# Scores of 8-wide heads on 32-row tiles of the array instead of a masked query tile, and the last attention by pairs of heads

### Which function is being tuned?

```python
def _mha(q_in, kv_in, ...):              # block 2: twice, HD = 8
    q = (q_in @ wq.T + bq).reshape(b, -1, HEADS, HD).transpose(0, 2, 1, 3)
    k = (kv_in @ wk.T + bk).reshape(b, -1, HEADS, HD).transpose(0, 2, 1, 3)
    v = (kv_in @ wv.T + bv).reshape(b, -1, HEADS, HD).transpose(0, 2, 1, 3)
    scores = jnp.einsum('bhqd,bhkd->bhqk', q, k) * HD ** (-0.5)
    p = jax.nn.softmax(scores, axis=-1)
    o = jnp.einsum('bhqk,bhkd->bhqd', p, v)
    return o.transpose(0, 2, 1, 3).reshape(b, -1, WIDTH) @ wo.T + bo
...
q = _rotate((xn @ wq).reshape(B, T_dec, 16, 8), cos, sin)      # block 3
k, v = (encoder_out @ wkv) ...                                 # k rotated too
q = q / jnp.maximum(jnp.linalg.norm(q, axis=-1, keepdims=True), 1e-12)
k = k / jnp.maximum(jnp.linalg.norm(k, axis=-1, keepdims=True), 1e-12)
attn = jax.nn.softmax(jnp.einsum('bqhd,bkhd->bhqk', q, k) * sqrt(8.0), axis=-1)
out = jnp.einsum('bhqk,bkhd->bqhd', attn, v).reshape(B, T_dec, 128)
return x + out @ wout
```

### What was edited?

The masked tile is replaced by a tile `q_t` of all queries, turned, without zeros. A scores product takes only the 32 rows of its head from the keys and from the queries. The four copies of 32 partitions become one of 128, on both engines, and the memset of the masked tile and the waits on it go. In `l3` the unit is no longer a head with all 512 keys but a pair of heads with half of the keys: the two heads' products alternate between two banks, one exponential reads both, and the outputs of a quad follow key block by key block, two units behind the scores. The lists of idle products stay.

```diff
--- before.py
+++ after.py
@@ -61,7 +61,7 @@
         self.group = 2 if self.turned else 4
         self.kb = keys // P
         self.per_head = keys // S
-        self.units = H * self.per_head
+        self.units = H if self.direct else H * self.per_head
         self.groups = H // self.group
         self.slots = min(2 * self.group, PROBS_SLOTS)
         self.rows = P // self.group
@@ -101,6 +101,11 @@
     def unit(self, v):
         return v // (4 * self.per_head), v // 4 % self.per_head, v % 4
+
+    def pair(self, j):
+
+        g, half, pp = j // 4, j // 2 % 2, j % 2
+        return g, half, 4 * g + 2 * pp
     def readers(self):
@@ -360,12 +365,11 @@
         ident = part["ident"]
         rope_cos, rope_sin = blocks(part["rope_cos"], TB), blocks(part["rope_sin"], TB)
         minus_half = sb("minus_half", [P, H])
-        m2_masks = sb("m2_and_query_masks", [P, H * S], F32R)
-        m_hi = [sb("m1_hi", [P, H * D], F32R), m2_masks[:, 0:H * C]]
-        m_lo = [sb("m1_lo", [P, H * D], F32R), m2_masks[:, H * C:2 * H * C]]
+        m_hi = [sb("m1_hi", [P, H * D], F32R), sb("m2_hi", [P, H * C], F32R)]
+        m_lo = [sb("m1_lo", [P, H * D], F32R), sb("m2_lo", [P, H * C], F32R)]
         k2_t, k3_t = blocks(m_hi[0][:, :], QUADS), blocks(m_lo[0][:, :], QUADS)
         m_hi, m_lo = [[m[:, :].rearrange("p (h n) -> p h n", h=H) for m in half] for half in (m_hi, m_lo)]
-        q_mask = m2_masks[:, :].rearrange("p (h q) -> p h q", h=H)
+        q_t = sb("queries_t", [P, QUADS, S], F32R)
         split, raw = {}, {}
         for name, rows, cols in (("wv1", D, INNER), ("wv2", C, INNER), ("wtext", D, D),
                                  ("waudio", C, D), ("wsa", D, 3 * D), ("wcaq", D, D), ("wcakv", C + 1, 2 * D),
@@ -517,6 +521,10 @@
                 for _ in range(IDLE_PRODUCTS.get(key, 0)):
                     nc.tensor.matmul(SC[2][:, :], split["wtext"][0][:, :], split["wv1"][0][:, 0:512], start=True, stop=True)
+
+            def rows_of_head(h):
+
+                return slice(32 * (h % 4), 32 * (h % 4) + 32)
             def block_of(pair, k):
                 cols = slice(k * P, (k + 1) * P)
...
@@ -850,11 +858,11 @@
                 h, part, s = u // ph.per_head, u % ph.per_head, ph.s
                 n = ph.scores_of(("max", u))
                 bank_free(SCORES_READ, n - 3)
-                wait_masked(ph, h)
+                wait_queries(ph, h)
                 bank = SC[n % 3]
                 for k, qb in enumerate(range(QB) if ph.per_head == 1 else (part,)):
-                    last = nc.tensor.matmul(bank[:, k * S:k * S + ph.keys], q_mask[:, h, qb * P:(qb + 1) * P],
-                                            keys_t[ph.name][:, h // 4, 0:ph.keys], start=True, stop=True)
+                    last = nc.tensor.matmul(bank[:, k * S:k * S + ph.keys], q_t[rows_of_head(h), h // 4, qb * P:(qb + 1) * P],
+                                            keys_t[ph.name][rows_of_head(h), h // 4, 0:ph.keys], start=True, stop=True)
                 last.then_inc(sem["attention_scores"], 1)
             def turn_shifted(ph, g):
@@ -876,8 +884,9 @@
                 pe.wait_ge(sem["attention_turned_shift"], ph.at("turned_shift", g + 1))
                 for k in range(2):
                     kb = 2 * half + k
-                    last = nc.tensor.matmul(PT[n % 2][:, k * S:(k + 1) * S], keys_t[ph.name][:, g, kb * P:(kb + 1) * P],
-                                            q_mask[:, 4 * g + i, :], start=True, stop=True)
+                    last = nc.tensor.matmul(PT[n % 2][:, k * S:(k + 1) * S],
+                                            keys_t[ph.name][rows_of_head(i), g, kb * P:(kb + 1) * P],
+                                            q_t[rows_of_head(i), g, :], start=True, stop=True)
                 last.then_inc(sem["attention_shifted"], 1)
             def half_outputs(ph, w):
@@ -909,23 +918,41 @@
                                           (right[0][:, :], right[1][:, :]))
                 last.then_inc(sem["attention_scores"], 1)
-            def head_scores(ph, h):
-
-                if h >= 2:
-                    pe.wait_ge(sem["attention_exp"], ph.at("exp", h - 1))
-                elif h == 0:
+            def pair_scores(ph, j):
+
+                if j >= 2:
+                    pe.wait_ge(sem["attention_exp"], ph.at("exp", j - 1))
+                elif j == 0:
                     for n in range(1, 4):
                         bank_free(SCORES_READ, ph.at("scores", 0) - n)
                 else:
                     for n in range(1, 3):
                         bank_free(TURNED_READ, ph.at("turned_banks", 0) - n)
                     bank_free(SCORES_READ, ph.at("scores", 0) - 1)
-                wait_masked(ph, h)
-                pair = (SC_PAIR, PT_PAIR)[h % 2]
-                for kb in range(TB):
-                    last = nc.tensor.matmul(pair[:, kb * S:(kb + 1) * S], keys_t["l3"][:, h // 4, kb * P:(kb + 1) * P],
-                                            q_mask[:, h, :], start=True, stop=True)
+                g, half, first = ph.pair(j)
+                wait_queries(ph, first)
+                pair = (SC_PAIR, PT_PAIR)[j % 2]
+                for k in range(2):
+                    kb = 2 * half + k
+                    for i in range(2):
+                        rows = rows_of_head(first + i)
+                        last = nc.tensor.matmul(pair[:, (2 * i + k) * S:(2 * i + k + 1) * S],
+                                                keys_t["l3"][rows, g, kb * P:(kb + 1) * P],
+                                                q_t[rows, g, :], start=True, stop=True)
                 last.then_inc(sem["attention_scores"], 1)
+
+            def pair_outputs(ph, part):
+
+                g, kb = part // TB, part % TB
+                pe.wait_ge(sem["attention_exp"], ph.at("exp", 4 * g + 2 * (kb // 2) + 2))
+                if kb == 0 and ph.at("out_scaled", g) > 0:
+                    pe.wait_ge(sem["attention_out_scaled"], ph.at("out_scaled", g))
+                for i in range(4):
+                    h = 4 * g + i
+                    last = nc.tensor.matmul(O[32 * i:32 * i + E2 + 1, 0:S], v_heads["l3"][:, kb, h, :],
+                                            probs_t[:, h % ph.slots, kb, :], start=(kb == 0), stop=(kb == TB - 1))
+                if kb == TB - 1:
+                    last.then_inc(sem["attention_heads"], 1)
             def turn_probs(ph, u):
...
@@ -996,15 +1013,16 @@
                     half_outputs(ph, ph.units // 4 - 1)
                     return
                 if ph.direct:
-                    head_scores(ph, 0)
+                    pair_scores(ph, 0)
                     yield
-                    for u in range(ph.units):
-                        if u % 2 == 0 and u // 2 + 1 < H:
-                            head_scores(ph, u // 2 + 1)
-                        if u % 2 == 0 and u // 2 >= ph.group:
-                            head_outputs(ph, u // 2 // ph.group - 1, [u // 2 % ph.group])
+                    for j in range(ph.units):
+                        if j + 1 < ph.units:
+                            pair_scores(ph, j + 1)
+                        if j >= 2:
+                            pair_outputs(ph, j - 2)
                         yield
-                    head_outputs(ph, ph.groups - 1)
+                    for part in range(ph.units - 2, ph.units):
+                        pair_outputs(ph, part)
                     return
                 if ph.t_rows:
                     queries_times_m(ph, 0)
@@ -1085,21 +1103,12 @@
                 act.wait_ge(sem[filled(key)], FILL[key])
                 copy(keys_turned(KEYS_FOR[chain], r, kb_count), keys_in_bank(kb_count, bank_of(key))).then_inc(sem[bank_read(key)], 1)
-            def masked(chain, s, r, bank):
-
-                for i in range(4):
-                    rows = slice(32 * i, 32 * i + 32)
-                    out = q_mask.rearrange("p (g i) q -> p g i q", i=4)[rows, 2 * r:2 * r + 2, i, :]
-                    last = copy(out, bank[rows, :].rearrange("p (g q) -> p g q", g=2))
-                last.then_inc(sem[bank_read((chain, s, f"qt{r}"))], 1)
-
             def turned_queries(chain, s):
                 yield "qt0"
                 key = chain, s, "qt0"
-                act.wait_ge(sem["masks_clear"], 1)
                 act.wait_ge(sem[filled(key)], FILL[key])
-                masked(chain, s, 0, bank_of(key))
+                copy(q_t[:, 0:2, :], bank_of(key)[:, :].rearrange("p (g q) -> p g q", g=2)).then_inc(sem[bank_read(key)], 1)
             def heads_turned(chain, s):
                 yield "nat_t"
@@ -1290,10 +1299,7 @@
             def shifted_turned(ph, g):
                 n = ph.scores_of(("turn", g))
                 act.wait_ge(sem["attention_scores"], n + 1)
-                for i in range(4):
-                    rows = slice(32 * i, 32 * i + 32)
-                    last = copy(q_mask[rows, 4 * g + i, :], SC[n % 3][rows, 0:S])
```

(58 more changed lines are left out.)

### Where does the old version spend its time?

How to read it: one execution, slowest core, us unless ns; L and a number is a source line. 1 busy time by engine, 2 the same in 40 slices (tenths; PEclk the granted TensorE clock), 3 DMA queues, 4 the chain that set the end, 5 groups by cost and what they waited for, 6 DMA issues and landing times.

```text
span 347.0 us, 5245 instructions; the slowest of 8 cores (339.8 to 347.0 us)
## 1 busy us (share of the span) xinstructions
PE 299.7 (86%) x1914; PEld 223.3 (64%) x1914; DVE 183.4 (53%) x424; ACT 171.4 (49%) x390; POOL 28.3 (8%) x50
## 2 busy tenths in 40 slices
PE   1778889989899999999967987978979978999994
PEld 0658677766777777687755765845737534677542
DVE  0545977626677657624555668723498711345002
ACT  0525676623566666617112543681317763336880
POOL 1100680002000000001120100000000000010000
PEclk9998999999999999999967999599987996999999
DMA  7992000000000000000000000000000000000000
GB/s 153 307 328 86 2 0 2 2 0 0 2 1 2 1 2 0 3 2 0 0 0 2 1 1 0 2 0 2 0 0 3 0 2 0 2 1 0 2 0 17
DMA packets 2459, 8.04 MB, mean 23 GB/s; under 512 B 705, under 2 KB 1442, under 8 KB 2050
## 3 DMA queue, kind: packets, MB, share of 16 engines
q1 hardware_dynamic: 2434, 7.70, 7.5%
HBM read 7.57 MB, written 0.13 MB: 22 GB/s over the span
## 4 chain that ended last, share of the span: by engine, by line
PE 67%; DVE 16%; ACT 7%; issue 4%; DMA 3%; POOL 1%; SPq 0%; DVEq 0%; POOLq 0%; ACTq 0%
PE scores L519 9%; PE heads_out L960 8%; PE turned L509 6%; DVE nmax L1802 4%; PE turned L879 4%; PE chain_bank L580 4%; PE heads_out L893 3%; PE scores L856 3%; PE scores L467 3%; PE scores L468 3%; PE scores L469 3%; DMA values<-fold_dram 3%; ACT m_and_query_masks L1038 2%; PE chain_bank L509 2%; DVE xhat L1422 2%
## 5 line engine op out<-in xcount | busy, mean ns | idle before, releaser
L1802 DVE TENSOR_REDUCE nmax<-scores 128x1 f32<-128x512 f32 (+1 forms) x96 | 63.7, 684 | 14.0 <-PE scores L856 9.5
L519 PE MATMUL scores<-wv_hi,wtext_hi 128*128 128x512 f32 x210 | 55.7, 410 | 0.0
L519 PEld LDWEIGHTS scores<-wv_hi,wtext_hi 128*128 128x128 f32 x210 | 39.0, 195 | 7.2
L1286 ACT ACTIVATE probs<-scores,nmax 128x256 f32<-128x256 f32 (+1 forms) x64 | 36.6, 577 | 3.6 <-DVE nmax L1802 3.6
L1306 ACT ACTIVATE probs_t<-turned 128x512 f32<-128x512 f32 x48 | 26.4, 596 | 11.9 <-PE turned L879 10.9
L509 PE MATMUL turned<-first,probs 128*128 128x128 f32 x192 | 29.1, 274 | 0.7 <-ACT probs L1286 0.5
L1920 POOL TENSOR_TENSOR rstd<-var_eps,minus_half 128x2 f32<-128x2 f32 (+1 forms) x10 | 7.3, 732 | 244.5 <-DVE var_eps L1415 235.3
L509 PEld LDWEIGHTS turned<-first,probs 128*128 128x128 f32 x192 | 23.1, 141 | 5.8 <-ACT probs L1286 1.7
L1844 DVE COPY out_t<-heads_out 128x256 f32<-128x256 f32 x12 | 5.1, 423 | 40.4 <-PE heads_out L893 21.1
L960 PE MATMUL heads_out<-probs_t,values 128*64 128x256 f32 x192 | 24.3, 387 | 2.3 <-issue 2.3
L1038 ACT ACTIVATE m_and_query_masks<-scores 32x256 fp32r<-32x256 f32 x32 | 12.0, 375 | 16.4 <-PE scores L509 16.1
(11 more groups left out here) (298 smaller groups left out, 596.3 us busy)
## 6 DMA issues: line engine op xcount, KB each, us to landing
kept<-kept_dram SPq DMA_DIRECT2D x1, 1536.0 KB, 25.1
values<-fold_dram SPq DMA_DIRECT2D x1, 1024.0 KB, 8.7
kept<-kept_dram SPq DMA_DIRECT2D x1, 1024.0 KB, 17.1
rows<-rows_dram SPq DMA_DIRECT2D x1, 960.0 KB, 13.2
keys<-fold_dram SPq DMA_DIRECT2D x1, 896.0 KB, 14.7
keys<-late_dram SPq DMA_DIRECT2D x1, 528.0 KB, 12.2
values<-wv_dram SPq DMA_DIRECT2D x1, 512.0 KB, 10.3
keys<-late_dram SPq DMA_DIRECT2D x1, 384.0 KB, 17.6
```

Source lines behind the costliest of these rows:

```text
L519: nc.tensor.matmul(SC[2][:, :], split["wtext"][0][:, :], split["wv1"][0][:, 0:512], start=True, stop=True)
L1286: last = nc.scalar.activation(out, src, ACT.Exp, bias=nmax[:, h * QB + qb:h * QB + qb + 1], accum_out=sums[:, qb, h:h + 1])
L1802: nc.vector.tensor_reduce(out, src, AX.X, ALU.max, negate=True).then_inc(sem["attention_max"], 1)
```

### What were the times without the change?

| what | value |
|---|---|
| three runs | 348.62, 352.04, 374.3 us (median 352.04) |
| span of the profiled execution, slowest core | 347.0 us (cores 339.8 to 347.0) |
| TensorE busy | 299.7 us, 86% |
| VectorE busy | 183.4 us, 53% |
| ScalarE busy | 171.4 us, 49% |
| GpSimd busy | 28.3 us, 8% |
| mean granted TensorE clock, slowest core | 0.945 |

### What did the forecast say?

Copies at query hand-overs, where the array stands still, and TensorE in the last attention were taken as the bounds. Gains of 2.0, 4.0, 0.5, 2.4 and 0.6 us, together 9.5, from about 351 us gave 341.5 us, range 335 to 350.

### Faster or slower?

Slower: a run takes 3.1% more time than it did.

The changed kernel is slower: 359.57 us (median of five runs, 356.92 to 360.85) against 349.32 us, ratio 1.031 with a 95% interval of 1.028 to 1.035. The medians take in every run, while the ratios leave out those in which the cores of one die took over 1% longer at a lower clock, as in the profiled execution (median 353.3 against 348.5 us). In it the mean granted clock is lower on all eight cores than on any core before: 0.856 to 0.883, against 0.945 to 0.979.

A forecast was written before the change was run, and what follows sets the result against it.

The forecast's parts named there:

- The way to slower: All three attentions: quarter-row products keep the clock low, last attention loses 12 us, other two some 4 us; 358 us, chance 0.09.
- Two heads' scores overlap, and a step falls from 1.22 to 1.02 us: Last attention: scores in different rows and banks overlap, leaving ScalarE's exponentials to set the step; 2.4 us over twelve steps.
- One copy over 128 partitions takes as long as one of the four: Query hand-overs: copy cost goes by free size, so one copy replaces four of 687 ns on VectorE or 375 ns on ScalarE.
- The price of the hand-overs, 6.5 us in all: Query hand-overs, three copies fewer each: first 2.0 us, shift hand-overs of second and third attention 4.0 us, remaining two 0.5 us.
- Clearing the mask tile on GpSimd was off the path: Memset of the masked query tile: held nothing up, so removing it was counted as no gain.
- The order by pairs and its shorter end, 0.6 us: End of last attention: the group of 32 output products, 1.95 us, becomes 16, 1.0 us less, of which 0.6 us counted.

### Why was the prediction wrong?

It forecast 341.5 us, faster; the measured time is 359.6 us.

- **The main cause: the 32-row products kept TensorE's clock down, and the sum had no term for it.** On the slowest core the granted clock in the three attentions (`self2`, `cross2` and `l3`) fell from 0.80, 0.84 and 1.00 to 0.54, 0.54 and 0.61, that is, at 1.2 GHz nearly all the time in the first two and most of it in the last. With all 128 rows in every scores product, which leaves the masking out, and nothing else changed, the new kernel took 332.8 us, ratio 0.956, instead of 359.6 us; the reverse, 32 rows put alone into the kernel before, took 373.7 us, ratio 1.075. So the narrow products cost 1.031 - 0.956 = 0.075 of 349 us, about 26 us, in the changed kernel. The clock fell in the kernel before as well, in the first of the three, but came back after 10.2 us; with 32 rows it stayed down for the 25.2 us that were left. Sixteen idle 128-row products put between them in the last attention brought its clock from 0.61 back to 1.00 and its time from 25.9 to 22.9 us. Whether they do it by filling the array or by filling TensorE's waits stays open, and so does why three of the eight cores kept 1.00 through the last attention without them.
- **The way to slower was named, and given too little weight.** The prediction had products on a quarter of the rows keep the clock at the lower level, with 358 us, and gave "slower" 0.09. The mechanism was right, and the time nearly so by two errors that cancel. The loss was put at 16 us (12 in the last attention, 4 in the other two) and was about 26 us; but it came on top of 332.8 us and not of 341.5 us. Against the kernel with 128 rows the last attention lost 5.2 us (25.9 against 20.7 us), the first two 5.5 and 11.0 us, and the serial stretches behind these two, which start at the low clock, 1.1 and 1.5 us. Where the heads' products do not overlap, with 32 rows put alone into the kernel before, the last attention lost 11.1 us (32.7 against 21.6 us), close to the forecast 12.
- **"Two heads' scores overlap, and a step falls from 1.22 to 1.02 us": right at full clock, lost at the low one.** While the clock held, a step took 0.98 us: four scores products 0.43 us instead of 0.67 us. On the three cores where it held to the end the last attention took 18.0 us instead of 21.6 us. At the low clock a step took 1.70 us, and TensorE set the pace again, the output products alone taking 0.97 us instead of 0.55 us. On the slowest core the 2.4 us of this term turned into a loss of 4.3 us.
- **"One copy over 128 partitions takes as long as one of the four": right.** 384 ns against 375 ns on ScalarE, 691 ns against 687 ns on VectorE.
- **The price of the hand-overs, 6.5 us in all: right for the copies, with nothing for the clock.** With 128 rows in every product, splitting the single copies into four again raised the time from 332.8 to 343.3 us, 10.5 us. Between cores at the same clock the four copies cost 6.5 us: 2.1 us ahead of the first of the three attentions, 1.6 us in it, 2.1 us in the second and 0.7 us elsewhere. The rest, about 4 us, is put down to the lower clock, 0.75 instead of 0.92 in the first attention on the slowest core.
- **"Clearing the mask tile on GpSimd was off the path": wrong.** The memset of 3.51 us held up two VectorE operations of a norm (3.68 us instead of 0.60 us), and TensorE behind them. From that norm's `rstd` to the next one's took 19.3 us with the memset and 15.9 us without it on cores at full clock, and 22.4 and 17.4 us on the slowest cores, where the clock fell in between. The queue of GpSimd had slack; the engine beside it had not.
- **The order by pairs and its shorter end, 0.6 us: right.** Alone it took the last attention from 21.6 to 20.8 us, ratio 0.998 (0.994 to 1.002) for the whole.

In ratios, from kernel to kernel: pairs -0.002, no memset and no masked tile -0.014, single copies -0.028, 32 rows +0.075. Their sum is +0.031 because each is the difference of two neighbouring measurements, so it proves nothing by itself. The second of these also takes the zeros out of the tile, which was not tried by itself, but cores at the same clock take the same with the zeros and without them (22.97 and 22.98 us in the first attention at 1.00). The memset's 3.4 us at full clock, or 5.0 us between the slowest cores, cover most or all of the 0.014 (0.014 x 349 = 4.9 us).

### What carries over to other kernels?

Before a product is narrowed to fewer rows, look at what clock its stretch would then be granted: here TensorE was busy 83 to 94% of the three attentions and the clock still stayed at the lower level for most of them, and every other product of the stretch, and the start of the next, paid for it. A zero-padded product over all rows can be the cheaper one; if the narrow form is wanted for its overlap, price the stretch at the low clock too. Look at all cores: the same narrow products made the last attention 3.6 us shorter than before on three cores and 4.3 to 5.8 us longer on five, and the slowest core is the one that counts. And price a standstill of TensorE at its length plus what the clock may lose (6.5 and 4 us here), and an operation of GpSimd by what VectorE does at that moment, not by GpSimd's own slack.

### What did the runs show of the hardware that was not expected?

- A busy TensorE does not by itself get the full clock back. With 32-row scores it was busy for 21.50 of 21.50 us in the last attention and was granted 0.52; with 128-row scores, in the kernel before, it came back to 1.00 after a low stretch of 10.20 us in which it was busy for 9.50 us. That the share of the array which the products fill decides whether it comes back fits all runs here. It is not shown by itself, as the idle products that brought the clock back filled TensorE's waits too.
- The same instructions can run at either level. On three cores of the changed kernel the last attention held 1.00 with 32-row scores and took 18.0 us; on the five others the clock fell 3.0 to 4.5 us after its start and it took 26.0 or 27.4 us. TensorE had been busy for 2.88 of the first 4.40 us on a core of either kind.
- 32-row products in different rows and banks do run side by side. The first four of the last attention started in pairs at 323.20 and 323.21 us. The Trainium skill, "TensorE: Matmul & The Clock Gate", section "Why this matters for your kernels", says that small products in distinct row groups run concurrently, with starts at most 4 ns apart; the trace agrees within the 10 ns that it resolves.
- The idle product of 512 columns took 0.43 us between column-tiled and row-tiled ones, and 0.23 us in a row of its kind. The Trainium skill, "TensorEngine Tiling (Array Packing)", section "Tiling Modes", says that changing the tiling mode drains TensorE; the trace fits that with the 0.20 us more, but no run tried it apart.
- Two VectorE operations beside a GpSimd memset of 3.51 us took 3.68 us instead of 0.60 us.
